# Sums of x with lnp's bias move from VectorE to POOL, and three operations move up at the round changes

### What does this kernel compute?

```python
x_in = _ln(x_ctx, lnkv_g, lnkv_b)
k, v = x_in @ wk + bk, x_in @ wv + bv
slots = q_mu + jnp.exp(q_logsig) * noise          # noise = layernorm(x)
for _ in range(3):
    prev = slots
    q = _ln(slots, lnq_g, lnq_b) @ wq + bq
    attn = softmax(einsum('bnd,bkd->bnk', k, q) / scale) + EPS_ATTN
    attn = attn / attn.sum(axis=1, keepdims=True)
    slots = einsum('bnk,bnd->bkd', attn, v) @ wu + bu + prev
    h = _ln(slots, lnm_g, lnm_b) @ w1 + b1
    slots = gelu(h) @ w2 + b2 + slots
    slots = _ln(slots + cond, lnp_g, lnp_b)
x = x + slots                                     # lnp_b is in this sum
x = x + ffn(layernorm(x))
```

### Which lines change?

The sums of `X` with `lnp_b` leave VectorE; POOL takes them in round one (t = 0), one batch of 128 x 512 in each of the steps 3 to 10. In the order of ACT, the scalings of the last two `XH` of a round (`apply_norms`) move: the one that stood behind the exponentials of step 17 comes behind the copy of step 18, so that this copy moves up, and the one of step 19 comes behind that step's exponentials instead of before them. On VectorE the row maximum of step 19 (the third of the new round) is taken first in the step, ahead of the scaling of `PR`.

```diff
@@ POOL
+        def both_rows(r):
+            return r[:, None, :].broadcast_to([P, J2, D])
...
                         if last:
-                            pool.wait_ge(x_shifted, J2 * b + J2)
+                            pool.wait_ge(x_shifted, b + 1)
...
+                if t == 0 and s - 3 in range(B) and not last:
+                    pool.tensor_tensor(X[:, s - 3], X[:, s - 3], both_rows(row("lnp_b")), ALU.add).then_inc(x_shifted, 1)
@@ ACT
             def apply_norms(t, s, last):
-                if s in (STEPS + 2, STEPS + 3):
-                    s = {STEPS + 2: -1, STEPS + 3: -1 if last else STEPS + 2}[s]
+                if last and s >= STEPS + 2:
+                    return
+                if not last and s in (STEPS + 1, STEPS + 2, STEPS + 3):
+                    s = {STEPS + 1: -1, STEPS + 2: STEPS + 1, STEPS + 3: STEPS + 2}[s]
...
                     copy_xt(act, ring(r, half, b), b % 2)
+                if s == STEPS + 2 and not last:
+                    apply_norms(t, s, last)
...
-                read_first = last or (mid and mid[1] == 1) or s in (STEPS + 1, STEPS + 2)
+                read_first = last or (mid and mid[1] == 1) or s in (STEPS + 1, STEPS + 2, STEPS + 3)
...
-                if read_first:
+                if read_first and (last or s != STEPS + 2):
                     apply_norms(t, s, last)
@@ DVE
-            def shift_x(b):
-                for j in range(J2):
-                    dve.tensor_tensor(X[:, b, j], X[:, b, j], row("lnp_b"), ALU.add).then_inc(x_shifted, 1)
...
-                if s in (LEAD, LEAD + 1):
-                    shift_x(s - LEAD + 5)
-                if s == LEAD + 4:
-                    shift_x(B - 1)
...
+                third = not last and s == STEPS + 3
+                if third:
+                    row_max(mid)
                 if high and high[1] == 0 and not behind:
                     scale_rows(high)
...
-                if mid and mid[1] == 0 and not (change or behind):
+                if mid and mid[1] == 0 and not (change or behind or third):
                     row_max(mid)
...
-                if t == ROUNDS - 2 and s >= STEPS + 2 and not last:
-                    shift_x(s - STEPS - 2)
```

More of the change, by code:

```diff
@@ L641, in rounds, with apply_q @@
                                    accum_out=absum[:, k:k + 1]).then_inc(mag_ready, 1)
[L642 to L645, removed]
+                def apply_q():
+                    if it := item(t, s, -Q_APPLY, last):
+                        r, half, b = it
+                        if half == 0 and s + Q_APPLY >= STEPS:
+                            ln_apply(act, lnq, (r - 1) * B + b, b, Y[:, b], XH[:, b], xq_ready)
+                apply_q()
                 mid = item(t, s, 1, last)
-                read_first = last or (mid and mid[1] == 1) or s in (STEPS + 1, STEPS + 2)
+                read_first = last or (mid and mid[1] == 1) or s in (STEPS + 1, STEPS + 2, STEPS + 3)
                 if not read_first:
```

### What did one profiled run look like?

How to read it: one execution, slowest core, us unless ns; L and a number is a source line. 1 busy time by engine, 2 the same in 40 slices (tenths; PEclk the granted TensorE clock), 3 DMA queues, 4 the chain that set the end, 5 groups by cost and what they waited for, 6 DMA issues and landing times. The chain is left out here.

```text
span 327.6 us, 6157 instructions
## 1 busy us (share of the span) xinstructions
PE 313.2 (96%) x1758; PEld 259.5 (79%) x1758; DVE 278.0 (85%) x816; ACT 227.8 (70%) x504; POOL 216.5 (66%) x417
## 2 busy tenths in 40 slices
PE   8899999999999989999999889899998889999985
PEld 8788887888888878888888777688875657777764
DVE  3699976989899899998998999988797998888763
ACT  2378985967576968776768675677556868777771
POOL 3169967245679867557798564677989688856331
PEclk9999999999999999999999999999999999999999
DMA  7999000000000000000000000000000000000001
GB/s 280 327 296 395 23 1 0 0 2 0 1 3 0 1 3 0 2 1 1 0 2 0 1 2 1 1 3 0 2 0 0 2 34 34 33 32 28 7 34 64
DMA packets 5312, 13.24 MB, mean 40 GB/s; under 512 B 672, under 2 KB 672, under 8 KB 4896
## 3 DMA queue, kind: packets, MB, share of 16 engines
q1 hardware_dynamic: 4160, 10.88, 9.2%
q10 hardware_dynamic: 1120, 1.98, 1.6%
HBM read 10.76 MB, written 2.10 MB: 39 GB/s over the span
## 5 line engine op out<-in xcount | busy, mean ns | idle before, releaser
L288 DVE BATCH_NORM_STATS2 stats<-S 128x6 f32<-128x256 f32 x112 | 42.1, 416 | 9.0 <-DMA S<-ctx 3.6
L339 PE MATMUL ps_mid<-XT,KT 128*128 128x256 f32 x192 | 46.0, 383 | 3.4 <-ACT XT L355 3.4
L339 PE MATMUL ps_low<-V,PR 128*128 128x257 f32 x192 | 46.1, 382 | 0.9 <-DVE PR L886 0.6
L339 PE MATMUL ps_mid<-XT,wt 128*128 128x256 f32 x192 | 45.6, 380 | 0.8 <-ACT XT L355 0.7
L339 PE MATMUL ps_low<-wn,GT 128*128 128x256 f32 x192 | 45.4, 379 | 0.0
L339 PEld LDWEIGHTS ps_low<-V,PR 128*128 128x128 f32 x192 | 36.1, 190 | 7.4 <-DVE PR L886 2.5
L339 PEld LDWEIGHTS ps_mid<-XT,KT 128*128 128x128 f32 x192 | 34.6, 190 | 8.5 <-ACT XT L355 4.8
L306 POOL TENSOR_TENSOR lnm_ab<-lnm_mv,mhalf 128x2 f32<-128x2 f32 x24 | 17.3, 720 | 35.7 <-DVE lnm_mv L296 35.7
L339 PEld LDWEIGHTS ps_low<-wn,GT 128*128 128x128 f32 x192 | 36.3, 190 | 5.0
L339 PEld LDWEIGHTS ps_mid<-XT,wt 128*128 128x128 f32 x192 | 34.7, 190 | 5.1 <-ACT XT L355 1.2
L355 ACT ACTIVATE XT<-ps_t 128x512 f32<-128x512 f32 x56 | 33.0, 589 | 7.8 <-PE ps_t L331 7.8
(11 more groups left out here) (127 smaller groups left out, 708.0 us busy)
## 6 DMA issues: line engine op xcount, KB each, us to landing
S<-ctx SPq DMA_DIRECT2D x8, 256.0 KB, 3.8
X<-x SPq DMA_DIRECT2D x8, 256.0 KB, 3.6
out<-X SPq DMA_DIRECT2D x8, 256.0 KB, 2.0
rowv<-rows SPq DMA_DIRECT2D x1, 1920.0 KB, 10.6
wf<-w_fc_t SPq DMA_DIRECT2D x1, 1024.0 KB, 11.4
wf<-w_proj_t SPq DMA_DIRECT2D x1, 1024.0 KB, 13.6
wt<-w_tr ACTq DMA_DIRECT2D x1, 512.0 KB, 4.4
wn<-w_nat ACTq DMA_DIRECT2D x1, 512.0 KB, 5.6
```

The source lines that it names most:

```text
L288: dve.bn_stats(ln.st[:, at, j, 0:6], tiles[:, j]).then_inc(ln.stats_done, 1)
L339: last = pe.matmul(dst(m), lhs_t[:, c, m * P:(m + 1) * P], rhs[:, c, 0:n], start=(c == 0), stop=(c == 1))
```

### How fast was the old version?

| what | value |
|---|---|
| median of 3 runs | 330.46 us (330.3 to 330.9) |
| the profiled execution, its span | 329.51 us, 327.6 us |
| busy PE, DVE, ACT, POOL | 313.2, 278.0, 227.8, 216.5 us |
| PE idle, waiting for a copy to XT (L355) into `ps_mid` | 4.1 us in 7 waits, longest 1.1 |
| DVE sums of X with lnp_b (L839) | 16, median 416 ns, from 185.8 to 226.2 us |
| PE busy in 115-120, 125-130 us (first change) | 4.01, 4.83 of 5.00 us |
| PE busy in 180-185, 190-195, 205-210 us (second change) | 3.88, 4.19, 4.24 of 5.00 us |
| PE busy in each 5 us from 60 to 115 and from 215 to 250 us | 5.00 of 5.00 us |
| DVE busy in 60-65, 65-70, 70-75, 75-80, 80-85 us | 4.46, 4.53, 4.64, 4.67, 4.06 of 5.00 us |
| POOL busy in the same five | 1.60, 2.38, 3.32, 2.48, 3.23 of 5.00 us |

### Faster or slower?

About level: a run takes 0.39% less time than it did.

The kernel after took 328.99 us (median of 6 runs, 328.74 to 329.19) against 330.28 us of the kernel before beside it (6 runs, 329.5 to 330.9): a ratio of 0.9961, interval [0.9948, 0.9974], so 0.39% or 1.3 us faster. The forecast was 328.3 us, range 326.8 to 330.3.

The account below looks back on a forecast made before the run. TensorE, busy 96% of the span, bounds the rounds, so its idle time at the two round changes counts. Sum: 330.46 - 2.9 (sums) + 0.3 (reordering) + 0.4 (round one) = 328.3 us, range 326.8 to 330.3.

Parts of the forecast that it names:

- The main cause of the gain: Second round change: taking the 16 sums of x with lnp's bias off VectorE should return about 2.9 us.
- The reordering at the round changes: Both round changes: next copies wait for POOL's query coefficients, and Y comes up to 0.9 us later; 0.3 us lost.
- its slower case: Round one: VectorE stretched 0.8 us in eight steps, about half absorbed; late Y 0.7 us per change: 332.2 us; slower 0.10.
- the overlap: Round changes: VectorE's chain sets POOL's query coefficients, for which the next copies wait; Y up to 0.9 us later.
- The copy moved up: Either round change: the copy ahead of XH's scaling should shrink the 0.99 us wait, with little of it lasting.
- Round one: Steps with POOL's eight sums of about 1.3 us: VectorE's slack hides most of the stretching; 0.4 us lost.

### Why was the forecast right on the side and short on the size?

The forecast was 328.3 us, and 328.99 was measured; the kernel is faster by 1.3 us, not by 2.2. The main cause of the gain was named rightly: with the sums alone moved to POOL, and the order at the round changes left as it was, the kernel took 0.9923 of its time before (2.4 us less). Three terms of the sum were mis-sized, two of them by a good deal, and for these two the forecast had the mechanism only in part. The gain was 0.8 us larger than forecast and the losses 2.3 us larger; that the time still came within 0.7 us of the forecast is in part luck.

- The main cause of the gain, the 16 sums off VectorE at the second round change, was forecast at 2.9 us. With the sums alone moved, that stretch went from 40.28 to 37.21 us: 3.1 us. A further 0.6 us came in the FFN, where TensorE's waits for VectorE fell from 3.0 to 2.4 us in every kernel without the sums on VectorE, and stayed at 3.0 with the reordering alone. The forecast looked for no gain there. How it comes about is argued from the traces and not tested: the last two sums, at 225.31 us, took 1.81 us where the pairs before took 0.72; without them VectorE's next lnp moments came 0.76 us sooner, and POOL's coefficients for the FFN kept that lead (231.81 us for 232.57).
- The reordering at the round changes was forecast to lose 0.3 us over both. It lost 1.9 us: 28.36 against 27.40 us at the first change, 38.13 against 37.21 at the second, with and without it. Alone, on the kernel before, it made the kernel slower by 0.51%. The forecast saw the cause (the last scaling of XH behind the exponentials makes Y, and POOL's coefficients behind Y, up to 0.9 us late) but took the delay to be all but hidden; its slower case, 0.7 us at either change, was nearer to the truth. Putting back this one scaling, with the moved copy and the maximum left up, gave back 0.8 us at each change, and the kernel took 0.9935 of its time before. With the scaling moved, Y came 0.90 us later, counted from the start of the change, as forecast, and TensorE lost nearly all of it, since every piece behind waits for the one before: Y for ACT's scaling, POOL's coefficients for Y, ACT for the coefficients. The step that failed is the overlap: the forecast had VectorE's chain set the coefficients, so that a late Y would cost little; but VectorE's moments for them were ready at 124.87 us, and POOL began them at 128.19, behind Y (123.52 and 125.94 in the kernel before).
- The copy moved up did shrink TensorE's wait, from 0.99 to 0.33 us, and that was worth nothing, as forecast: with the scaling put back and the copy up, TensorE waits 0.34 and then 0.93 us; with the copy down too, 1.12 and then 0.17. The later copy stands behind query coefficients that POOL began as soon as VectorE had the moments for them (done at 122.69 us, begun at 122.77), in both kernels 7.6 us into the change.
- Round one was forecast to lose 0.4 us, as VectorE's slack would hide most of what POOL's fuller steps cost. It lost 1.0 us, and not by POOL's load: with the eighth sum moved from step 10 to step 3, the loss was gone, and all eight sums were still there. One collision set it off, 1.26 us of POOL beside a VectorE instruction that then took 1.51 us for 0.46; a second one followed from it (0.90 us for 0.35). The same collision two steps earlier, of the sixth sum, cost TensorE nothing, as 0.92 us of VectorE's idle time stood behind it; behind the eighth stood 0.47 us. The slack was there on average, and not in the step that needed it.

In the traces the terms add up: -3.1 and -0.6 from the sums, +1.0 in round one, +1.9 for the reordering and +0.1 left at the first change make -0.7 us, the difference of the spans (326.9 and 327.6). The timed difference of 1.3 us is larger, as the profiled execution of before was 0.8 us quicker than its median. So more than two thirds of what the sums gave, 2.9 of 3.7 us, went into the reordering, the moved scaling above all, and the collision of one sum.

Why the VectorE instruction lasts as long as POOL's is told by the Trainium skill, "SBUF — State Buffer", section "Who interferes with whom": VectorE and GpSimd share a pair of SBUF ports under an exclusive lock, an instruction of VectorE with two inputs in SBUF contends with one of GpSimd that reads there, and the order of issue decides which of them blocks. The trace agrees: the ternary step, which makes ternary weights from two tiles in SBUF, starts 0.03 us behind the sum and ends at 94.31 us, 0.28 us behind the end of the sum.

### What carries over to other kernels?

Work moved to a less busy engine is not only a matter of that engine's load: look at what the other engine runs beside it in each step, and put it where that engine waits anyway. A wait of the bounding engine that a reordering shortens is worth something only if what it waits for next comes sooner as well; follow the piece that was moved back (here a scaling, then Y, coefficients, exponentials, copy) as far as the piece that was moved up. A change of several parts that gains a little may hold a part that gains more and one that loses: run the parts alone.

### What did the runs show of the hardware?

- A VectorE instruction of 128 x 256 with two SBUF inputs took 1.51 and 1.53 us instead of 0.46 and 0.47 when it began 0.02 to 0.03 us behind a POOL addition of 128 x 512 (1.26 us). The POOL additions did not stretch: all eight took 1.26 to 1.27 us.
- The two instructions that scale PR on VectorE took 1.37 us beside two POOL additions of 128 x 256 (1.46 us), and 0.62 us beside a POOL power of 128 x 2 elements that lasted 0.70 us (both at 81.03 us in the kernel after). In these rows only the wide POOL instructions were in VectorE's way.
- POOL can be the one that is longer: its power of 128 x 2 elements took 0.77 to 0.97 us beside VectorE's sums of X (seven times in the second change of the kernel before, from 185.94 to 212.80 us), and 0.70 to 0.71 us on average in the same stretch with the sums alone moved away. The rows show the overlap; what this alone cost was not tested.
